# A post-norm decoder on eight cores: dependent VectorE operations as parts of their own, experts chosen by pairwise comparison, and a new order of all parts

**Trace summary.** The page is one execution under the profiler, slowest core; times in us unless marked ns, Lnnn a source line. Parts: engine busy times, 40 slices in busy tenths (PEclk is TensorE's granted clock), DMA queues, the critical chain, the costliest instruction groups (busy, mean ns, idle before and its releaser), DMA issues.

```text
span 238.1 us, 4937 instructions; the slowest of 8 cores (234.7 to 238.1 us)
## 1 busy us (share of the span) xinstructions
PE 203.8 (86%) x1723; PEld 155.4 (65%) x1723; DVE 171.3 (72%) x506; ACT 131.8 (55%) x309; POOL 104.9 (44%) x156
## 2 busy tenths in 40 slices
PE   6567999989998787768777868999999999999991
PEld 5546779879776544455455556767787777777680
DVE  2029969975779798989899786886876883764631
ACT  2022359898799976644587274775772332433410
POOL 2014334771965989637355546327361231300202
PEclk9999999999999999999999797999999999999998
DMA  6999963424331344211021000001000000000010
GB/s 128 317 333 313 339 222 86 121 69 116 94 112 39 61 141 122 64 39 39 30 69 39 0 3 0 3 0 36 4 0 3 0 3 22 0 4 0 0 48 23
DMA packets 9881, 18.08 MB, mean 76 GB/s; under 512 B 1664, under 2 KB 8960, under 8 KB 9344
## 3 DMA queue, kind: packets, MB, share of 16 engines
q1 hardware_dynamic: 9856, 17.76, 25.6%
HBM read 17.23 MB, written 0.52 MB: 75 GB/s over the span
## 4 chain that ended last, share of the span: by engine, by line
PE 39%; DVE 7%; issue 2%; ACT 2%; POOL 1%; POOLq 0%; DVEq 0%; ACTq 0%
PE ps L1525 18%; PE ps L1552 10%; PE ps L1537 3%; PE ps L693 2%; PE ps L775 2%; PE ps L1355 1%; DVE h_k_masked L893 1%; PE ps L747 1%; ACT h_k_masked L826 1%; DVE h_scores L865 1%; PE ps L758 1%; PE ps L710 1%; PE ps L791 0%; ACT h_q_t L830 0%; DVE fa_norms L1382 0%
## 5 line engine op out<-in xcount | busy, mean ns | idle before, releaser
L1525 PE MATMUL ps<-w_hi,shared 128*128 128x352 f16 x192 | 41.8, 313 | 0.4 <-DVE shared L1587 0.4
L603 POOL TENSOR_TENSOR w_lo<-w_staged,w_hi 128x400 f16<-128x400 f32 x32 | 30.5, 961 | 5.1 <-ACT w_staged L598 5.1
L1561 ACT ACTIVATE ex_silu<-ps 128x176 f32<-128x176 f32 x48 | 15.0, 319 | 29.0 <-PE ps L1525 28.8
L952 POOL TENSOR_TENSOR h_scores<-h_scores,h_row_max 128x512 f32<-128x512 f32 x16 | 17.0, 1070 | 29.0 <-DVE h_row_max L868 29.0
L1587 DVE SCALAR_TENSOR_TENSOR shared<-ex_silu,ex_coefs,ps 128x176 f32<-128x176 f32 x48 | 18.7, 394 | 13.6 <-ACT ex_silu L1561 13.4
L1552 PE MATMUL ps<-w_hi,shared 128*128 128x256 f16 (+1 forms) x136 | 25.3, 273 | 0.0
L1525 PEld LDWEIGHTS ps<-w_hi,shared 128*128 128x128 f16 x192 | 18.0, 98 | 8.6 <-issue 1.4
L1525 PE MATMUL ps<-w_lo,shared 128*128 128x352 f16 x96 | 22.2, 312 | 0.0
L292 POOL TENSOR_SCALAR ln_odd_rstd<-ln_odd_mv 128x1 f32<-128x1 f32 x12 | 2.7, 222 | 36.8 <-DVE ln_odd_mv L278 36.7
L1552 PE MATMUL ps<-w_lo,shared 128*128 128x256 f16 (+1 forms) x68 | 18.5, 272 | 0.0
L1599 DVE TENSOR_TENSOR shared<-ps,shared 128x512 f16<-128x512 f32 (+1 forms) x20 | 12.1, 607 | 8.0 <-ACT shared L1576 7.8
(11 more groups left out here) (221 smaller groups left out, 526.0 us busy)
## 6 DMA issues: line engine op xcount, KB each, us to landing
w_staged<-in_experts SPq DMA_DIRECT2D x32, 200.0 KB, 2.5
shared<-in_ffn SPq DMA_DIRECT2D x1, 2048.0 KB, 26.5
shared<-in_four SPq DMA_DIRECT2D x1, 1920.0 KB, 14.6
w_late<-in_late SPq DMA_DIRECT2D x1, 1487.0 KB, 19.4
w_c<-in_c SPq DMA_DIRECT2D x1, 1024.0 KB, 21.6
early<-in_a_qk SPq DMA_DIRECT2D x1, 512.0 KB, 5.8
h_x_t<-in_x_t SPq DMA_DIRECT2D x4, 128.0 KB, 12.8
early<-in_a_vo SPq DMA_DIRECT2D x1, 512.0 KB, 7.9
```

The lines of the kernel that those rows point to most:

```text
L603: e.tensor_tensor(k.w_lo[:, cols], we[:, i % STAGED, :], k.w_hi[:, cols], ALU.subtract).then_inc(k.w_lo_done, 1)
L952: e.tensor_tensor(halves(u, half), halves(u, half), largest, ALU.subtract).then_inc(s.shifted, 1)
L1525: m = e.matmul(GU[i % 2][:, 0:2 * FE], xt[:, u % 2, a, n, :], gu[c][:, n, unit, :], start=(a + c + n == 0), stop=(a == 1 and n == KC - 1))
L1561: nc.scalar.activation(act[:, i % 2], GU[i % 2][:, 0:FE], ACT.Silu, scale=LOGIT).then_inc(s.silu, 1)
```

**Timings so far.**

| what | value |
|---|---|
| time, median of 3 runs | 239.01 us (238.5 to 263.09) |
| profiled execution: its own time, span of the slowest core | 239.99 us, 238.1 us |
| spans of the cores | 234.7 to 238.1 us |
| TensorE matmul busy | 203.8 us (86%) |
| VectorE busy | 171.3 us (72%), 506 instructions |
| ScalarE busy | 131.8 us (55%) |
| GpSimd busy | 104.9 us (44%) |
| granted TensorE clock, mean over the span | 0.981 (this core) |

**Computes.**

```python
x = ln(x + alibi_attention(x))            # 16 heads, 64 positions, biases
x = ln(x + wide_attention(x, ctx))        # one head of 256, 128 keys
x = ln(x + int8_ffn(x))                   # 256 -> 1024 -> 256, rows quantised
x = ln(x + fourier_attention(x))          # q, kv = fft(..); z / sqrt(sum |z|^2) per head; cumsum(kv)
x = ln(x + w8a8_cross_attention(x, ctx))  # 16 heads, rows of x and of o quantised
x = ln(x + moe(x))

def moe(x):
    probs = softmax(x @ Wr)                        # 8 experts
    weights, selected = top_k(probs, 2)            # not normalised again
    C = einsum('tk,tke->te', weights, one_hot(selected, 8))
    shared = sigmoid(x @ Wsg) * swiglu(x, Sg, Su, Sd)     # 704 columns
    return einsum('te,eth->th', C, all_experts(x)) + shared   # 176 columns each
```

**Patch.**

1. Where a part held several VectorE operations that wait for one another, each is now a part of its own with its own number in `DUE`: the statistics of the LayerNorm (three), the quantisation of rows, the largest score, the outputs of attention, the router's choice, the inverse root.
2. The two best experts are found by comparing every pair of the 8 probabilities and counting, and not by taking the maximum twice. Twelve operations a tile stand where seventeen stood.
3. The inverse root of the Fourier attention takes one step of higher order and one Newton step, eight operations, where three Newton steps, ten operations, stood; a constant of it is moved into the table `idft`. ScalarE writes the squares so that the sum over them reads neighbouring elements.
4. ScalarE and TensorE have no wait for the first constants of their own any more, and the load of these constants is placed behind the first weights.
5. All numbers of `DUE` are written anew, for every engine.

```diff
@@ the parts of the LayerNorm (other chains are cut in the same way)
-def norm_stats(k, dve, ph, u):
+def norm_vector(k, dve, ph, part, u):
     ln, p = k.ln[ph % 2], u % 2
-    dve.wait_ge(ln.sum, count(ph, u))
-    dve.bn_stats(ln.bn[:, p, :], ln.r[:, p, :]).then_inc(ln.stats, 1)
-    dve.wait_ge(ln.stats, count(ph, u))
-    dve.bn_aggr(ln.mv[:, p, :], ln.bn[:, p, :]).then_inc(ln.moments, 1)
...
+    if part == "stats":
+        dve.wait_ge(ln.sum, count(ph, u))
+        dve.bn_stats(ln.bn[:, p, :], ln.r[:, p, :]).then_inc(ln.stats, 1)
+    if part == "moments":
+        dve.wait_ge(ln.stats, count(ph, u))
+        dve.bn_aggr(ln.mv[:, p, :], ln.bn[:, p, :]).then_inc(ln.moments, 1)
...
@@ the table, a few lines of it
-        (FOURIER, "norms"): (84.9, 95.4, 103, 113.6),
-        (ROUTING, "exp"): (135.9, 149.6, 171.9, 190.2),
-        (EXPERTS, "store"): (184.6, 214, 214.4, 223),
+        (FOURIER, "norms"): (81.9, 91, 98.1, 107.5),
+        (ROUTING, "exp"): (126.5, 139.7, 160, 180.1),
+        (EXPERTS, "store"): (202.8, 206.4, 206.9, 213.3),
...
@@ Fourier attention, ScalarE and VectorE
-            nc.scalar.activation(sq, A[u % 2], ACT.Square).then_inc(s.squared, 1)
+            nc.scalar.activation(sq.rearrange("p (s h r) -> p s r h", s=2, h=H),
+                                 A[u % 2].rearrange("p (s r h) -> p s r h", s=2, h=H), ACT.Square).then_inc(s.squared, 1)
...
-                            sq.rearrange("p (s r h) -> p s h r", s=2, h=H), X, ALU.add).then_inc(s.norm2, 1)
+                            sq.rearrange("p (s h r) -> p s h r", s=2, h=H), X, ALU.add).then_inc(s.norm2, 1)
...
-                e.wait_ge(s.inv, at)
-                e.tensor_tensor(product, y, y, ALU.mult).then_inc(s.inv, 1)
-                e.wait_ge(s.inv, at + 1)
-                e.scalar_tensor_tensor(out=product, in0=product, scalar=-0.5, in1=n2[:, p], op0=ALU.mult,
+                e.wait_ge(s.inv, t)
+            if step in (1, 5):
+                e.tensor_tensor(h, y, y, ALU.mult).then_inc(s.inv, 1)
+            if step == 2:
+                e.tensor_tensor(h, h, n2[:, p], ALU.mult).then_inc(s.inv, 1)
+            if step == 3:
+                e.scalar_tensor_tensor(out=cubic, in0=h, scalar=-10.0 / 3.0, in1=h, op0=ALU.add,
...
@@ the choice of experts
-        if r in (1, 2):
-
-            mark, of = (one, pr) if r == 1 else (two, rest)
-            ready()
-            link(e.tensor_reduce(st[:, 7:8], of, X, ALU.max))
-            ready()
-            link(e.scalar_tensor_tensor(out=mark, in0=of, scalar=st[:, 7:8], in1=k.rank, op0=ALU.is_equal,
-                                        op1=ALU.mult))
-            ready()
-            link(e.tensor_reduce(st[:, 0:1], mark, X, ALU.max))
-            ready()
-            link(e.tensor_scalar(mark, mark, st[:, 0:1], 2.0, ALU.is_equal, ALU.mult))
...
+        if step == 6:
+
+            ready(5)
+            link(e.tensor_tensor(pairs[:, :, 0:E8], pr.unsqueeze(1).broadcast_to([P, E8, E8]),
+                                 pr.unsqueeze(2).broadcast_to([P, E8, E8]), ALU.is_ge))
+        if step == 7:
...
+            ready(7)
+            link(e.tensor_tensor(pairs[:, :, 0:E8], pairs[:, :, 0:E8], k.lower[:], ALU.mult))
+        if step == 8:
+            ready(8)
+            link(e.tensor_reduce(one, pairs[:], X, ALU.add))
+        if step == 9:
+            ready(8)
+            link(e.tensor_reduce(two, pairs[:, :, 0:E8].rearrange("p a b -> p b a"), X, ALU.add))
+        if step == 10:
+
+            ready(10)
+            link(e.tensor_tensor(one, one, two, ALU.is_lt))
+        if step == 11:
+            ready(11)
+            link(e.scalar_tensor_tensor(out=co[:, p, 0:E8], in0=pr, scalar=CO_SCALE, in1=one, op0=ALU.mult,
+                                        op1=ALU.mult))
@@ the start of ScalarE and of TensorE
-            k.wait_first(e)
```

More of the change, by code:

```diff
@@ L36 @@
 Q_SCALE = HD ** -0.5
-RSQRT_GUESS, NEWTON = 0x5F3759DF, 3
+RSQRT_GUESS = 0x5F3759DF
+INVERTED = 8
 GW, EW = KC * NU * 2 * FE, KC * NU * 2 * FE + NH * D
@@ L80 @@
     "sync": {
-        (ALIBI, "load"): (1.6, 2, 4.3, 6.5),
-        (WIDE, "load"): (34.9, 36.7, 38, 50.3),
-        (CROSS, "load"): (75, 76.8, 82.7, 83.6),
-        (EXPERTS, "store"): (184.6, 214, 214.4, 223),
+        (ALIBI, "load"): (1.1, 1.6, 4.3, 6.1),
+        (WIDE, "load"): (10.2, 41.9, 52.4, 58.4),
+        (CROSS, "load"): (56.6, 57.5, 89.7, 114.5),
+        (EXPERTS, "store"): (202.8, 206.4, 206.9, 213.3),
         ("prepare", "vo_and_rows"): (2.5,),
-        ("prepare", "others"): (3.4, 3.9, 4.8, 5.2),
@@ L87 @@
-        ("split", "load"): (5.7, 6.1, 7, 7.5, 34.4, 36.2, 43.2, 44.2, 48.6, 49.9, 56.2, 57.5, 58.4, 59.3, 61.6,
-            63.9, 69.1, 74.6, 75.9, 76.4, 81, 82.3, 84.5, 87.9, 90.7, 94.9, 104.2, 105.2, 111.9, 113.2, 119.5,
-            152.4),
+        ("prepare", "others"): (3.4, 3.9, 5.2, 5.7),
+        ("split", "load"): (4.8, 6.5, 7, 7.9, 31.5, 36.6, 37.5, 40, 41.4, 45.6, 48.7, 49.6, 51.9, 56.1, 60.2,
+            60.6, 65.9, 66.8, 74.8, 75.7, 79.3, 87.5, 88.4, 89.3, 97.9, 98.9, 104.3, 113.2, 114.1, 135.9, 136.8,
+            142.4),
@@ L90 @@
+        ("prepare", "small"): (2,),
     },
     "gpsimd": {
[L92 to L108, removed]
@@ L109 @@
-        (CROSS, "sum"): (129.7, 139.7, 161.1, 181.3),
-        (CROSS, "rstd"): (132.2, 141.7, 163.7, 182.8),
-        (ROUTING, "exp"): (135.9, 149.6, 171.9, 190.2),
[L112 to L115, removed]
+        (ALIBI, "apply"): (39.9, 47.2, 54.6, 62.8),
@@ new lines @@
+        (WIDE, "apply"): (58, 64.4, 71.3, 81),
+        (FFN, "apply"): (76.7, 86, 92.7, 102.8),
+        (FOURIER, "apply"): (94.2, 106.2, 111.7, 123.6),
+        (CROSS, "apply"): (123.1, 134.4, 155.6, 176.2),
+        (EXPERTS, "apply"): (202.2, 205.8, 206.3, 212.7),
+        (ALIBI, "rows"): (18.2, 29.1, 29.8, 33.6),
+        (ALIBI, "shift"): (14.7, 17.2, 26.2, 28.1, 31.6, 32.6, 42.6, 43.6),
+        (ALIBI, "rstd"): (38.2, 46.2, 53.6, 61.8),
+        (WIDE, "rstd"): (57, 63.3, 70.1, 79.9),
@@ new lines @@
+        (FFN, "rows"): (66.7, 67.4, 73.2, 90.9),
+        (FFN, "round"): (68.7, 77.2, 81.6, 89.8),
+        (FFN, "rstd"): (75.7, 84.9, 91.6, 101.5),
+        (FOURIER, "cross"): (89.3, 99.3, 106.7, 114),
+        (FOURIER, "rstd"): (93.2, 104.2, 110.6, 122.2),
+        (CROSS, "rows"): (96.3, 130.4, 144.3, 152.2),
+        (CROSS, "shift"): (105.2, 107.1, 117.6, 118.9, 128.3, 129.4, 143.3, 145.9),
+        (CROSS, "sum"): (119.9, 131.3, 151.5, 173.1),
+        (CROSS, "rstd"): (121.4, 133.4, 153.8, 175.1),
@@ L131 @@
[L131 to L139, removed]
@@ L147 @@
[L147 to L153, removed]
+        (ALIBI, "keys"): (10.4, 16.6, 27.8, 38),
@@ new lines @@
+        (ALIBI, "values"): (12.2, 20.6, 31.6, 41.9),
+        (ALIBI, "exp"): (21.4, 24.5, 27.3, 29.3, 32.7, 34, 43.7, 46.4),
+        (ALIBI, "probs"): (25.5, 25.9, 31.1, 33.2, 41.4, 42.7, 50.8, 51.5),
+        (ALIBI, "turned"): (29.8, 43.2, 49.4, 58.3),
+        (WIDE, "x_turned"): (41.1, 48.3, 56, 64.3),
+        (WIDE, "queries"): (44.2, 51.3, 58.8, 67.8),
+        (WIDE, "exp"): (46.9, 53.9, 62.1, 74.1),
+        (WIDE, "values"): (48.6, 54.3, 62.8, 75.1),
+        (WIDE, "probs"): (52, 57.2, 63.6, 75),
@@ new lines @@
+        (FFN, "x_turned"): (62.6, 68.1, 74.5, 83.7),
+        (FFN, "gelu"): (66, 71.2, 77.3, 86.5),
+        (FFN, "turned_0"): (70.6, 79.4, 84.1, 91.8),
+        (FFN, "turned_1"): (72.2, 81.3, 85.6, 93.2),
+        (FOURIER, "x_turned"): (78.2, 87.5, 93.7, 103.8),
+        (FOURIER, "square"): (80.9, 90, 97.1, 106.8),
+        (FOURIER, "turned"): (88.3, 98.3, 104.5, 112.5),
+        (CROSS, "turned"): (96.8, 109.1, 117.2, 127.5, 148.6, 171),
+        (CROSS, "keys"): (100.4, 112.8, 122.2, 134.3),
@@ new lines @@
+        (CROSS, "values"): (107.3, 117.8, 130, 158),
+        (CROSS, "exp"): (106.2, 108.2, 118.6, 120, 129.4, 130.8, 148.1, 148.9),
+        (CROSS, "probs"): (109.5, 110.4, 120.5, 121.7, 132.9, 133.4, 156.9, 158.8),
+        (ROUTING, "x_high"): (124.2, 136.4, 157.4, 178.1),
+        (EXPERTS, "silu"): (126.7, 132.7, 134, 136.2, 136.9, 138.7, 139.7, 140.6, 142.4, 142.9, 144.6, 146.5,
[3 rows of a table added]
+        (EXPERTS, "h_high"): (141.1, 146, 149.4, 151.7, 154.5, 161.5, 165, 168.7, 171.4, 174.9, 180.9, 185.3,
+            187.5, 191.1, 194, 197.4, 199.6, 203.5, 206.1, 208.8),
@@ L154 @@
+        ("prepare", "fourier"): (19.6, 28.3, 28.8, 33.7),
+        ("prepare", "ffn_round"): (47.3, 56.3, 57.4, 59.1),
+        ("prepare", "heads_turned"): (36.3, 45.9),
+        ("prepare", "heads_scales"): (44.5,),
+        ("split", "high"): (23.7, 34.6, 35.4, 36.8, 38.5, 39.4, 40.3, 45, 49.9, 52.2, 53, 55.1, 60.1, 60.9,
+            66.9, 68.3, 69.2, 78.5, 79.9, 81.8, 92.3, 94, 94.8, 95.7, 102.3, 110.8, 124.4, 137.1, 138.9, 141.6,
+            143.1, 153.7),
     },
     "vector": {
-        (ALIBI, "keys"): (9.8, 17.4, 24.8, 36.5),
@@ L157 @@
[L157 to L166, removed]
@@ L191 @@
```

(156 more changed lines are left out.)

209 lines of the change are left out of this document (79 added, 130 removed), and 12 rows, old and new, of the table DUE.

**Forecast.** TensorE was taken to bound the kernel: 203.8 us of work plus about 34 us idle. From 239.0 us, 5.6 us for shorter VectorE operations and 3.0 us for filled pauses were subtracted, giving about 230.4 us, range 226 to 236 us.

**Outcome.** Change in run time: -5.1%.

The changed kernel takes 227.34 us (median, 227.15 to 227.8), against 239.52 us before: 12.2 us less, a ratio of 0.9491 with a 95% interval of 0.9465 to 0.9516. One execution of the kernel before took 263.09 us; all ratios leave out executions in such a slower state. The spans of the cores lay between 234.7 and 238.1 us and lie between 224.0 and 225.8 us now.

The account below looks back on a forecast made before the run.

Parts of the forecast that it names:

- What bounds the kernel: TensorE, full from 160 to 220 us; only filling its idle gaps, some 29 us before 160 us, can win time.
- The shorter operations: VectorE's reduction of squares, inverse root and choice of experts: 6.5 us less work, 5.6 us of it taken off the time.
- The filled pauses: Other tiles' work in VectorE's dependent chains, pauses of 0.2 to 0.4 us in some 25 groups: 3 us gained.
- The rest of the new order: The new order beyond the filled pauses: counted as nothing.
- The other side: TensorE's gaps are GpSimd and ScalarE latencies, VectorE only waits more, new order fits worse: about 241 us; within 2%: 0.16.

**Why the prediction had the outcome and not its reasons.**

**The main cause.** The largest part of the gain is that VectorE's dependent operations no longer stand behind one another. With the order and the number of waits untouched, but each part of a chain waiting for the operation just ahead of it, the changed kernel takes 235.70 us and not 227.34 us: 8.4 us, against the 12.2 us that the change gained. That run puts somewhat more pauses back than the change had filled, 13.7 us of VectorE's time and not 11.7 us, so by proportion some 7 us of the gain are the filled pauses; this is an estimate. Putting back the old arithmetic costs 2.5 us (229.81 us), putting back the old start 1.2 us (228.57 us). The parts were measured one at a time and need not add up. The other part that is measured is the new order itself: with the pauses back the kernel is still 4.8 us faster than the old order and start with the same arithmetic (235.70 against 240.49 us). Taken one after the other and as shares of the time before, the steps to the changed kernel are 0.64% slower for the arithmetic in the old order, 1.95% faster for the order and the start with the pauses unfilled, and 3.78% faster for filling them: 5.09% in all.

**What bounds the kernel: right in the main.** The prediction said that TensorE is full from 160 us on, and that time is won only by filling its gaps before that, by bringing tiles to the experts sooner. The first expert matmul went from 148.7 to 132.8 us, and TensorE is full from 160 us on after too. Of the 12.3 us by which the span of the slowest core fell, 8.7 us are less idle time of TensorE. The other 3.6 us are less busy time (203.8 to 200.2 us), which the prediction had held fixed since the matmuls are the same; why it fell is open.

**The shorter operations, 5.6 us of the sum: mis-sized, and misplaced.** VectorE's saving was forecast well in total: the reduction of the squares takes 682 ns (686 forecast), and the lines of the three changes fell by 7.5 us (6.5 forecast). The parts were less close. The new operations of the choice on 64 or 72 elements take 229 to 354 ns and not the 200 ns assumed, so that the choice saved 3.0 us and not 3.6. The inverse root came out at 1.6 us a tile and not 1.9; 1.1 us of its saving over four tiles comes from its first operation, which was not edited and is told of below. The square on ScalarE, which the prediction let "give back a little" and put at nothing, went from 597 to 1048 ns: 1.8 us more on ScalarE for the 1.4 us less on VectorE. What failed is the step from VectorE's time to the kernel's. The same arithmetic in the old order took 240.49 us against 239.31 us, a ratio of 1.0064: every part stays in its place on each engine, and VectorE's idle time grew from 66.8 to 72.7 us. Only in the new order is the arithmetic worth 2.5 us. That VectorE was the fuller engine between 80 and 140 us did not mean that its saved time would reach the end.

**The filled pauses, 3 us of the sum: mis-sized, two to three times too small.** They were read from the idle column, 0.2 to 0.4 us a group. That column holds the gap of 0.03 to 0.04 us behind an operation one waits for. It does not hold that an operation which waits for nothing starts 0.08 us before the end of the one ahead. The pair is worth 0.12 us, 98 more operations overlap after the change, and VectorE gets 11.7 us back in overlap and short gaps. The Trainium skill, in "Perfetto Trace Analysis", section "Optimizing Scalar/DVE Operations", says that of an operation's access overhead the profile shows about twice the time for which the engine is busy with it, since the half that waits for the write's acknowledgement overlaps with the next instruction; the trace agrees with an overlap, of 0.08 us. The Trainium skill, in "VectorE: DVE Perf Modes", section "The DRAIN you can't avoid", says of eight copies in a row that a semaphore after each costs nothing extra; for the small operations here the measurement differs and decides: the same seven operations, in the same order, took 0.43 us more from the first start to the last when they waited for one another (1.01 us and not 0.58).

**The rest of the new order, counted as nothing: wrong.** The order and the start were worth 4.8 us with the pauses back in, of which putting back the start alone accounts for 1.2 us. And the filled pauses need the order around them: with 84 operations put between the links of chains in the old order, overlapping starts rose to 301, nearly as many as the 308 of the changed kernel, and the kernel took 251.85 us. VectorE then stood idle for 72.6 us in stretches of 0.15 us and more, and not 53.2 us. So the splitting is not a local gain that can be added to any order; the place of every part on all engines was made anew for it.

**The other side.** The prediction's way to 241 us was that shorter operations only make VectorE wait more. That is what happened to the arithmetic by itself (240.49 us). It did not happen to the change, since the order moved too. The range of 226 to 236 us held the result, and the predicted 230.4 us was 3.1 us too high. That it came so close is in part luck: the parts behind it were set the wrong way round, 5.6 us for the arithmetic, 3.0 us for the pauses and nothing for the order, where the runs show 2.5 us, some 7 to 8 us and a share for the order, and the errors nearly cancel.

**What to carry to other kernels.**

In a statically ordered kernel with many small VectorE operations, count the operations that wait for the one just ahead, and price each pair by the starts in the timeline, overlap included, and not by the idle column; then put another tile's operation between, but order all engines anew with it. Expect little of shorter operations as long as the order stays: 4.5 us less of VectorE's busy time gave nothing here. When a layout is changed for the engine that reads, look at the engine that writes as well. To price a pause, swap a wait for another and add none: 196 added waits for an event that was long over cost 4.0 us here (231.38 us and not 227.34).
